# Three tiles' products on ScalarE, half taps summed in PSUM, and a chunk's convolution put ahead of a tile

## What was changed

Tiles 2, 3 and 4 of the first job are multiplied by ScalarE, one corner of one tap in each instruction (36 for a tile); VectorE's products of them go. Tile 2 takes over the split buffer that tile 1 had, tile 1 a whole one. Image 1's depthwise filter runs as 18 half taps that keep their sums in three banks of PSUM and write x at the last tap. TensorE and ScalarE do tile 1 ahead of that filter's norm, and the turn and convolution of image 1's first chunk ahead of tile 5. The last codes are named by VectorE instead of GpSimd, and GpSimd gathers tile 6 ahead of tile 5.

```diff
+    def half_tap(self, dve, b, h, k, sums):
+        v = self.xpad[:, b * PADDED:(b + 1) * PADDED].rearrange("p (r w) -> p r w", w=WP)
+        v = v[:, h * H // 2 + k // 3:h * H // 2 + k // 3 + H // 2, k % 3:k % 3 + W]
+        xb = self.x[:, b, h * HW // 2:(h + 1) * HW // 2].rearrange("p (r w) -> p r w", w=W)
+        sums = sums.rearrange("p (r w) -> p r w", w=W)
+        n = TAPS * h + k
+        if n:
+            dve.wait_ge(self.done[b], n)
+        dve.scalar_tensor_tensor(sums if k < TAPS - 1 else xb, v, self.kern[:, k:k + 1], sums if k else xb,
+                                 ALU.mult, ALU.add).then_inc(self.done[b], 1)
...
+    APART = 2
+    BY_SCALAR = 2, 3, 4
...
         def slot(T):
-            return 0 if T == 0 else (T - 1) % SLOTS
+            return T if T < 2 else (T - 1) % SLOTS
...
-        score = [tools.ps(ctx, "score", [P, PX]) for _ in range(max(SLOT) + 1)]
+        sums_ps = tools.ps(ctx, "lead_score", [P, 3 * PX])
+        score = [sums_ps[:, PX:2 * PX], sums_ps[:, 2 * PX:3 * PX]] + [
+            tools.ps(ctx, "score", [P, PX])[:] for _ in range(max(SLOT) - 1)]
...
-        lead_ps = tools.ps(ctx, "lead_ps", [P, PX])
+        lead_ps = sums_ps[:, 0:PX]
...
+        tap_sums = sums_ps[:, 0:HW // 2]
...
@@ TensorE, tile
-                pe.wait_ge(weighted, T + 1)
-                if T == 1:
-                    pe.wait_ge(early_weighted, 2)
+                if T not in BY_SCALAR:
+                    pe.wait_ge(weighted, by_dve(T) + 1)
                 for g in range(3):
+                    if T in BY_SCALAR:
+                        pe.wait_ge(act_weighted, 12 * (3 * BY_SCALAR.index(T) + g + 1))
...
@@ TensorE, first_job
                 turn_zq(NPX)
+                tile(0, 0, 1)
                 pe.wait_ge(delta_ready, 1 + NPX)
                 depthwise.pe_norm(pe, 1, dps)
                 depthwise.pe_kernels(pe, 1, dps)
-                for T in range(1, 5):
+                for T in range(2, 5):
                     tile(0, T // TPC, T % TPC)
                 norm(1)
-                tile(0, 5 // TPC, 5 % TPC)
                 prepare(1, 0, "x")
                 prepare(1, 0, "conv")
+                tile(0, 5 // TPC, 5 % TPC)
...
@@ ScalarE, new; tile; first_job
+            def product(T, g):
+                act.wait_ge(landed(T), quads_of(T))
+                for k in range(3 * g, 3 * g + 3):
+                    for c in range(CORNERS):
+                        v, at = quad(T, k)[:, c * P:(c + 1) * P], (T * TAPS + k) * CORNERS + c
+                        act.activation(v, v, ACT.Identity, scale=weights[0][:, at:at + 1]).then_inc(act_weighted, 1)
...
                     act.copy(turned_x[g], tps[g]).then_inc(turn_saved, 1)
+                    if T + 1 in BY_SCALAR[1:]:
+                        product(T + 1, g)
...
                 tile(0, 0, 0)
+                act.wait_ge(wps_ready, 1)
+                for g in range(3):
+                    product(BY_SCALAR[0], g)
+                tile(0, 0, 1)
                 depthwise.act_norm(act, 1)
-                for T in range(1, 5):
+                for T in range(2, 5):
                     tile(0, T // TPC, T % TPC)
                 norm(1)
-                tile(0, 5 // TPC, 5 % TPC)
                 prepare(1, 0, "x")
                 prepare(1, 0, "conv")
+                tile(0, 5 // TPC, 5 % TPC)
...
@@ VectorE, new; first_job
+            def name_code(n, u):
+                dve.wait_ge(sel_step, 2 * (PXT * (n - 1) + u + 1))
+                dve.scalar_tensor_tensor(code[:, u:u + 1], block_id[:, u, 0:1], float(PER), fine_id[:, u, 0:1],
+                                         ALU.mult, ALU.add).then_inc(coded, 1)
...
                 for u in range(PXT):
                     choose(NPX, u)
+                for u in range(PXT):
+                    name_code(NPX, u)
                 place(0, 2, 4)
                 tile(0, 0, 1)
...
-                for t in range(TAPS):
-                    if t % 3 == 0:
-                        T = 2 + t // 3
-                        tile(0, T // TPC, T % TPC)
-                    if t == 3:
+                for t in range(2 * TAPS):
+                    if t == TAPS:
                         weigh(0, 2, 4)
-                    depthwise.tap(dve, 1, t)
+                    depthwise.half_tap(dve, 1, t // TAPS, t % TAPS, tap_sums)
                 norm(1)
...
@@ GpSimd, first_job
                 for u in range(PXT):
                     fetch(NPX, u)
+                rows(6)
                 apart.wait_ge(x_added, 1 + 2 * NPX)
-                for T in range(5, ITILES):
+                rows(5)
+                for T in range(7, ITILES):
                     rows(T)
```

More of the change, by code:

```diff
@@ L977, in slot @@
         def slot(T):
-            return 0 if T == 0 else (T - 1) % SLOTS
+            return T if T < 2 else (T - 1) % SLOTS
         def quad(T, k):
-            if T != 1:
+            if T != APART:
                 return quads[slot(T)][:, k, :]
@@ L986, in quad, with landed, by_dve @@
             return early_quads[(k > 3) + (k > 4)][:, (k - at) * QUAD:(k - at + 1) * QUAD]
+        def landed(T):
+            return early_in if T == APART else quads_in[slot(T)]
+        def by_dve(T):
+            return T - sum(t < T for t in BY_SCALAR)
         def quads_of(T):
-            return 16 * TAPS * (1 if T < 2 else (T - 1) // SLOTS + 1)
+            return 16 * TAPS * (1 if T < 3 else (T - 1) // SLOTS + 1)
         tap0, t2 = carve(runs, [TAPS * P, 3 * P])
@@ L996, in finale @@
         norm_ = ImageNorm(tools, ctx)
-        score = [tools.ps(ctx, "score", [P, PX]) for _ in range(max(SLOT) + 1)]
+        sums_ps = tools.ps(ctx, "lead_score", [P, 3 * PX])
+        score = [sums_ps[:, PX:2 * PX], sums_ps[:, 2 * PX:3 * PX]] + [
+            tools.ps(ctx, "score", [P, PX])[:] for _ in range(max(SLOT) - 1)]
         turn_ps = tools.ps(ctx, "turn_ps", [P, PXT, P])
         z_ps = tools.ps(ctx, "z_ps", [P, PXT, P])
-        lead_ps = tools.ps(ctx, "lead_ps", [P, PX])
+        lead_ps = sums_ps[:, 0:PX]
         otp = xtp = lead_ps[:, 0:CH].rearrange("p (t n) -> p t n", t=TPC)
         off_lead, off_ps = lead_ps[:, 0:CH], score[0][:, 0:CH]
-        wps = score[1][:, 0:TPC * TAPS * CORNERS]
+        tap_sums = sums_ps[:, 0:HW // 2]
+        wps = score[1][:, PX - TPC * TAPS * CORNERS:PX]
         tps = [s[:, 0:3 * P] for s in score[2:5]]
@@ L1045, in finale @@
         early_in = tools.sem(ctx, "early_quads_in")
-        early_weighted = tools.sem(ctx, "early_quads_weighted")
+        act_weighted = tools.sem(ctx, "weighted_by_scalar")
         weighted = tools.sem(ctx, "weighted")
@@ L1245, in step @@
                     g, w = 2 * s + k % 2, slice(k // 2 * P, (k // 2 + 1) * P)
-                    o = score[SLOT[k]][:]
+                    o = score[SLOT[k]]
                     high, low_ = chunk_of(zh_early, zh_late, n), chunk_of(zl_early, zl_late, n)
@@ L1401, in step @@
                     act.wait_ge(score_ready, NPR * S + k + 1)
-                    act.activation(run[s % 2][k], score[SLOT[k]][:], ACT.Identity, bias=nc2[:, m:m + 1])\
+                    act.activation(run[s % 2][k], score[SLOT[k]], ACT.Identity, bias=nc2[:, m:m + 1])\
                         .then_inc(act_took, 1)
@@ L1649, in step @@
                     r = run[s % 2][k % 2]
-                    dve.scalar_tensor_tensor(r, score[SLOT[k]][:], nc2[:, m:m + 1], r,
+                    dve.scalar_tensor_tensor(r, score[SLOT[k]], nc2[:, m:m + 1], r,
                                              ALU.add, ALU.max).then_inc(dve_took, 1)
@@ L1662, in norm @@
                 if j < 0:
-                    dve.wait_ge(depthwise.done[b], TAPS)
+                    dve.wait_ge(depthwise.done[b], 2 * TAPS)
                     norm_.dve_moments(dve, x[:, b, :])
@@ L1677, in tile @@
                 n = TAPS * CORNERS
-                if u == 0:
+                if u == min(v for v in range(TPC) if tile_no(j, r, v) not in BY_SCALAR):
                     if T:
-                        dve.wait_ge(weighted, T)
+                        dve.wait_ge(weighted, by_dve(T))
                     dve.tensor_copy(wps, weights[j % B][:, r * (TPC * n):(r + 1) * (TPC * n)]).then_inc(wps_ready, 1)
-                dve.wait_ge(early_in if T == 1 else quads_in[slot(T)], quads_of(T))
+                dve.wait_ge(landed(T), quads_of(T))
                 dve.wait_ge(wps_ready, chunk_no(j, r) + 1)
[L1684 to L1694, removed]
+                q4 = quads[slot(T)].rearrange("p k (j c) -> p (k j) c", c=P)
+                dve.tensor_tensor(q4, bc(wps[:, u * n:(u + 1) * n], P), q4, ALU.mult).then_inc(weighted, 1)
             def first_job():
@@ L1761, in gather @@
                 pool.indirect_dma_start(cand_of(n, u), None, code_rows, off).then_inc(cand_sem(n, u)[0], 16)
+                if n == NPX:
+                    return
                 pool.tensor_scalar(block_code[:, u:u + 1], block_id[:, u, 0:1], float(PER), None, ALU.mult)\
@@ L1775, in fetch @@
```

(21 more changed lines are left out.)

## What the kernel has to compute

```python
x = x + _L1_conv_ref(_gn(x), codebook)            # nearest of 8192 codes, by pixel
x = x + _L2_conv_ref(_gn(x), Wk, bk)              # kern = relu(mean(x) @ Wk.T + bk); depthwise 3x3
z = _gn(x)
for s in (1, 2):                                  # deformable convolution, twice
    offset = conv3x3(z, off_w[s], off_b[s])       # 2 x 9 offsets for each pixel
    sampled = sum of 4 corners: gather(z, corner) * bilinear weight     # for 9 taps
    z = relu(group_norm(einsum("bckhw,ock->bohw", sampled, dw[s])))
x = x + z
```

## The kernel as it stood

| | |
|---|---|
| time, median of 3 | 1943.05 us (1933.62 to 1950.38) |
| profiled execution: its own time | 1940.02 us |
| its span | 1938.2 us, 22882 instructions |
| PE busy | 1391.5 us (72%) |
| DVE busy | 1159.1 us (60%) |
| ACT busy | 411.5 us (21%) |
| POOL busy | 998.8 us (52%) |
| mean granted TensorE clock | 0.846 of full speed |

### Profiler output for the unedited kernel

The page is one execution under the profiler, slowest core; times in us unless marked ns, Lnnn a source line. Parts: engine busy times, 40 slices in busy tenths (PEclk is TensorE's granted clock), DMA queues, the critical chain, the costliest instruction groups (busy, mean ns, idle before and its releaser), DMA issues.

```text
span 1938.2 us, 22882 instructions
## 1 busy us (share of the span) xinstructions
PE 1391.5 (72%) x7855; PEld 960.6 (50%) x7898; DVE 1159.1 (60%) x1477; ACT 411.5 (21%) x1287; POOL 998.8 (52%) x979
## 2 busy tenths in 40 slices
PE   5889994999999868764568765656665756666566
PEld 2445552444444424333556665445654545565566
DVE  4568686799999999784853633333624422544342
ACT  2330002133333324232121111111111111111012
POOL 5168572234433333564766566464654645565660
PEclk9899997999999988997778877777877877787777
DMA  4140000111111104334467666574655656565651
GB/s 148 39 142 2 1 0 0 39 48 49 49 50 46 30 28 143 106 120 146 142 179 225 193 180 178 160 204 139 200 167 154 210 153 195 165 206 159 189 169 51
DMA packets 111112, 232.84 MB, mean 120 GB/s; under 512 B 14676, under 2 KB 60500, under 8 KB 110748
## 3 DMA queue, kind: packets, MB, share of 16 engines
q0 software_dynamic: 58176, 191.30, 34.0%
q1 hardware_dynamic: 52828, 40.17, 6.6%
HBM read 205.15 MB, written 26.26 MB: 119 GB/s over the span
## 4 chain that ended last, share of the span: by engine, by line
PE 42%; issue 15%; another core or an unknown queue 13%; DVE 8%; ACT 2%; POOL 1%; DMA 0%; DVEq 0%; ACTq 0%; POOLq 0%
PE score L1271 15%; PE turn_ps L1280 8%; PE score L1249 4%; PE score L1250 4%; PE score L1248 4%; DVE max_region L1650 2%; PE score L1182 2%; DVE x L267 2%; PE turn_ps L1152 1%; PE lead_ps L1211 1%; DVE code_region L1686 1%; DVE n_stats L152 1%; ACT max_region L1443 1%; PE lead_ps L1202 1%
## 5 line engine op out<-in xcount | busy, mean ns | idle before, releaser
L1650 DVE SCALAR_TENSOR_TENSOR max_region<-score,nc,max_region 128x512 f32<-128x512 f32 x504 | 347.9, 740 | 49.4 <-PE score L1250 43.4
L1843 POOL DMA_INDIRECT code_region<-corners,lead_region x252 | 250.5, 994 | 153.3 <-issue 76.8
L675 POOL TENSOR_TENSOR prod_acc<-prod_acc,prod_pool 128x752 f32<-128x752 f32 (+8 forms) x112 | 149.2, 1332 | 102.3 <-DVE prod_pool L648 94.9
L1525 DVE TENSOR_TENSOR lead_region<-lead_ps,lead_region 128x54 f32<-128x54 f32 x24 | 5.1, 213 | 327.3 <-PE lead_ps L1211 239.8
L1271 PE MATMUL score<-ident,code_region 128*128 128x128 f32 x1008 | 148.5, 306 | 47.1 <-issue 46.8
L1280 PE MATMUL turn_ps<-code_region,max_region 128*128 128x128 f32 x864 | 138.2, 315 | 61.0 <-issue 31.9
L1843 POOL DMA_INDIRECT early_region<-corners,lead_region x136 | 133.3, 980 | 73.5 <-issue 38.4
L1686 DVE TENSOR_TENSOR code_region<-score,code_region 128x4608 f32<-128x4608 f32 x28 | 138.4, 4953 | 50.8 <-DMA code_region<-corners,lead_region 49.9
L1843 POOL DMA_INDIRECT max_region<-corners,lead_region x130 | 123.5, 950 | 86.3 <-PE score L1271 41.4
L1280 PE MATMUL turn_ps<-max_region 128*128 128x128 f32 x432 | 91.0, 367 | 104.3 <-ACT max_region L1443 66.8
L1843 POOL DMA_INDIRECT late_region<-corners,lead_region x126 | 119.6, 950 | 88.0 <-issue 33.2
(11 more groups left out here) (210 smaller groups left out, 2657.2 us busy)
## 6 DMA issues: line engine op xcount, KB each, us to landing
corners<-lead_region SPq DMA_DIRECT2D x72, 192.0 KB
corners<-lead_region SPq DMA_DIRECT2D x8, 576.0 KB
code_rows<-codes_n SPq DMA_DIRECT2D x8, 516.0 KB, 4.2
codes_t<-in_codes_t SPq DMA_DIRECT2D x8, 512.0 KB, 3.7
codes_n<-in_codes SPq DMA_DIRECT2D x8, 512.0 KB, 4.5
code_region<-corners,lead_region POOLq DMA_INDIRECT x252
x<-in_x SPq DMA_DIRECT2D x2, 1152.0 KB, 6.9
out<-x SPq DMA_DIRECT2D x4, 576.0 KB
```

Of the source, the lines that this page charges most:

```text
L675: pool.tensor_tensor(to, to, v, ALU.add).then_inc(pooled, 1)
L1650: dve.scalar_tensor_tensor(r, score[SLOT[k]][:], nc2[:, m:m + 1], r, ALU.add, ALU.max).then_inc(dve_took, 1)
L1843: pool.indirect_dma_start(quad(T, k), None, table[j].rearrange("n s c -> n (s c)"), bass.IndirectOffsetOnAxis(index[j % B][:, at:at + 1], 0))\
```

## Measured

About level: a run takes 0.46% more time than it did.

| | before | after |
|---|---|---|
| median | 1940.47 us (1928.56 to 1956.15) | 1948.95 us (1938.92 to 1963.05) |
| ratio after to before | | 1.0046, 95% interval 1.003 to 1.0062 |
| profiled execution: its own time, span | 1940.02, 1938.2 us | 1956.91, 1955.1 us |
| ScalarE busy | 411.5 us (21%) | 442.2 us (23%) |
| VectorE busy | 1159.1 us (60%) | 1149.5 us (59%) |

A forecast was written before the change was run, and what follows sets the result against it. VectorE was taken to set the order: normalisation about 13 us earlier plus 3 to 5 us from the first chunk made 16 to 18 us, 16 counted, giving 1927 us, between 1913 and 1943.

The forecast's parts named there:

- 16 were forecast: Whole change: normalisation about 13 us earlier plus 3 to 5 us at the first chunk, 16 us counted at the end.
- VectorE sets the order: Around image 1's filter: VectorE's nine taps and three tile products delay the normalisation, and later chunks and tiles follow.
- three products off it are worth 14.9 us: VectorE between image 1's taps: products of tiles 2, 3 and 4, 4.96 us each, go; 14.9 us saved.
- half taps cost 2 us: Image 1's filter on VectorE: eighteen half taps replacing nine whole ones give back an estimated 2 us.
- ScalarE idles enough under the taps: ScalarE during image 1's filter: idle time holds 36 product instructions a tile, at most 9.7 us.
- TensorE's tiles 2 to 4 still end before the normalisation: TensorE during image 1's filter: with products on ScalarE, these tiles still finish before image 1's normalisation ends.
- The codes come 4 us earlier: Last code fetch, issued at 917.4 us before: naming codes on VectorE brings it some 4 us forward.
- tile 1 ahead of the filter uses that up: TensorE before image 1's filter matmuls: tile 1, now ahead, consumes the some 4 us gained on the codes.
- Turning the first chunk during tile 5's product fills a wait of 7.1 us: TensorE after image 1's normalisation: first chunk's turn and convolution fill its wait for tile 5's product, gaining 3 to 5 us.
- GpSimd's gathers move along: GpSimd from tile 10 on: gathers wait for TensorE's tiles, so they shift with them; no separate size given.
- a way to a slower kernel: Strongest opposing case: late ScalarE copies, 1.7 us half taps, delayed filter, gathers colliding with stores; 1950 us, no separate chance.

## Review

### Why the prediction was wrong

It forecast 1927 us, 13.5 us less than the kernel before takes; the kernel takes 8.5 us more. The main cause: the change put TensorE's tile 1 ahead of image 1's filter, and tiles 5 and 6 back to back behind the first chunk, and at both places this work fell under 18 gathers that GpSimd issued without a gap, during which the other engines saw TensorE's results up to 17 us late. With both orders put back, and all else of the change kept, the kernel took 0.9973 (0.9933 to 1.0012) of the time before; with them it took 1.0046 (1.003 to 1.0062). So the two orders cost some 0.7%, by estimate 14 us, and the rest of the change shows no gain clear of noise: even then the filter's weights come 8 us later than before, behind the first 18 gathers, and the profiled stretch from tile 0's product to the turn of image 1's last chunk is 6.6 us shorter where 16 were forecast. A single wait that parted the second run of 18 into nines, with every order left as changed, moved tile 6's result from 1033.6 to 1018.1 us and the last chunk's turn 10 us forward; one that parted the first run moved the norm's matmul from 947.1 to 937.2 us.

- *VectorE sets the order; three products off it are worth 14.9 us, half taps cost 2 us.* The sizes were right: 18 half taps took 26.1 us (28.8 us less 2.7 us for the weights between them), nine whole ones 23.8 us. But from the filter's weights to the product of tile 5 the time fell by 7.6 us only, from 48.1 to 40.5 us. Most of the rest went into a wait of 5.4 us for TensorE, which had the second norm's matmul behind tile 4.
- *ScalarE idles enough under the taps, and TensorE's tiles 2 to 4 still end before the normalisation.* This was wrong. The price was near: 36 products took 10.6 to 10.9 us (0.29 us from one to the next) where at most 9.7 us were forecast. But they stand between ScalarE's copies for TensorE, so tiles 2 and 3 went at ScalarE's pace of some 12 us each, and the norm's matmul behind tile 4 came at 992.0 us, 4.9 us after the moments. Part of that is late sighting again: tile 4's last turn ends at 986.1 us by its record and is counted at 988.6 us, behind nine gathers.
- *The codes come 4 us earlier, and tile 1 ahead of the filter uses that up.* The first half held at the issue (the last fetch 15.3 us after tile 0's product instead of 20.4 us); the codes reached TensorE 1 us earlier only, since ScalarE saw tile 0's turns 8 us late, behind other gathers. The second half is the step that failed most: tile 1 cost not 4 us but 18.5 us between the moments (928.7 us) and the norm's matmul (947.1 us). Tile 1 itself is some 10 us of work; ScalarE's products of tile 2 held its copies for another 2 us at least (a turn counted at 931.0 us, copied from 932.9 us), and the third copy waited 11.5 us more for a turn that was seen only when the gathers of tiles 6 and 5 were through. With tile 1 behind the filter again the norm came 7 us earlier, not 18.5 us, for then the filter's weights waited behind the same gathers (10.7 us, where the kernel before waits 4.2 us).
- *Turning the first chunk during tile 5's product fills a wait of 7.1 us: 3 to 5 us.* The chunk's convolution did start earlier, and the gain still did not come. In the kernel before with this order alone the next chunk was turned 35.8 us after tile 5's product against 33.8 us. In the changed kernel it was 39.4 us, and 28.9 us with tile 5 ahead again, because the gathers of tiles 10 and 11 ran into each other while tile 6 was mixed.
- *GpSimd's gathers move along.* They did not: freed of the slow gathers under the taps, GpSimd ran ahead, waited 18.5 us and 7.6 us for buffers, and then found two free within one run of nine. An engine off the chain set when TensorE's results could be seen.
- The prediction named a way to a slower kernel, 1950 us, close to the measured time: late copies, half taps at 1.7 us each, a filter held up by tile 1, and gathers that collide with the chunk's stores. The copies and the held filter are what happened; half taps took 1.43 us, and the collision that the traces show is of gathers with the sighting of TensorE's results; one with stores is not shown.

What stays open: with only tile 5 put ahead of the chunk again the profiled stretch from tile 0's product to the last chunk's turn was as long as before (177.4 us), yet the kernel took 1.004 (1.0007 to 1.0074) of the time before. Each of the single repairs (one order put back, or one wait on GpSimd) has an interval that overlaps the change's; only the two orders together stand clear of it. A kernel with both waits on GpSimd and both orders as changed was not run, so the traces, and no time, show that it is the gathers that make the orders costly. Nor is it settled whether the matmuls themselves or the word of their end is held back. In the kernel after, the three groups of tile 4's turns, 1.3 us of work each by their records, are counted at 988.37, 988.49 and 988.62 us, so most of that work was done before the first count came: there the word was late, not the work. But in the kernel before with the chunk ahead of tile 5 alone, the last seven transposes of tile 5 also start one by one, from 988.95 to 995.96 us, under the end of a run of gathers and just behind it.

### What to carry to other kernels

Where one engine issues gathers back to back, look for waits that end 3 to 4 us after the last of them was issued: a chain that runs through TensorE at that point should meet a gap in the gathers, and here one wait on GpSimd made it. Work moved to an idle engine is not free where that engine's copies stand between two others; here 36 small instructions a tile set the pace of two tiles. Ahead of moving a block in an in-order queue, ask what stands behind it: a norm's tiny matmul inherits every wait of the tile put in front of it.

### What was not expected of the hardware

- A matmul's result was seen by other engines 15 to 17 us after its modelled end in two places, while 18 gathers of 128 rows of 2 KB were issued at 1.25 us each, and about 4 us after the last of them; with a gap of 2.7 to 2.9 us after nine, it was seen in that gap. The first results in such a run can be seen at once: three of the second run, from 1008.6 to 1010.6 us, come within 0.1 us of their modelled end. VectorE's results are not held so: tile 7's product ends at 1010.10 us, amid the second run, and its semaphore counts at 1010.11 us.
- Gathers take 0.95 us of GpSimd and 2.35 to 3.33 us while VectorE runs whole-image taps with both inputs in SBUF; half taps with their sums in PSUM (1.42 us for 128x1152) did not slow them. With GpSimd faster in this way, the thinned stretches in which TensorE's results had been seen were gone.
- A 128x128 product on ScalarE, in place with a scale for each partition, is issued every 0.29 us, though a row of one lasts 0.39 us.
